# Attention and expert layer on one core: batch 0's key reads, rows of maxima, clears, and unused products on TensorE

## The edit

The first batch's keys are read back in two halves of four head pairs, each with its own semaphore. The rows of batch 0's maxima are issued ahead of batch 2's stack reads, one half by SyncE and one by ScalarE's queue. TensorE runs products of a constant tile that nothing reads: four at the start, sixteen after the projections of slot -2, three ahead of each pair of heads with maxima in slots -2 and -1. VectorE fills that tile first; the clears of the fourth ring buffer move from VectorE to GpSimd.

```diff
+        filler = sb("filler", [P, 512], BF16)
 ...
+        filler_set = sem("filler_set")
+        fourth_set = sem("fourth_set")
 ...
-        first_k_out, first_q_out, first_k_in = sem("first_k_out"), sem("first_q_out"), sem("first_k_in")
+        first_k_out, first_q_out = sem("first_k_out"), sem("first_q_out")
+        first_k_in = [sem(f"first_k_in{n}") for n in range(2)]
 ...
                 sp.wait_ge(first_k_out, 16 * PARTS)
-                for u in range(2):
-                    sp.dma_start(k_stack[b.ring][HALF * u:HALF * u + ROWS, :, :],
-                                 k_parts_dram[b.ring].rearrange("(g u) d c t -> u (d c) g t", u=2)[u]).then_inc(first_k_in, 16)
+                for n in range(2):
+                    pairs = slice(n * PAIRS // 2, (n + 1) * PAIRS // 2)
+                    for u in range(2):
+                        sp.dma_start(k_stack[b.ring][HALF * u:HALF * u + ROWS, pairs, :],
+                                     k_parts_dram[b.ring].rearrange("(g u) d c t -> u (d c) g t", u=2)[u][:, pairs, :]).then_inc(first_k_in[n], 16)
 ...
+            def row_maxima_in(b):
+                sp.wait_ge(max_rows_set, b.count(1, 1))
+                for u in range(2 if b.c else 1):
+                    sp.dma_start(q_stack[b.ring][HALF * u + ROWS:HALF * u + ROWS + 2, :, :],
+                                 max_rows[H * u:H * u + H, :]).then_inc(max_in[b.ring], 16)
+
             def slot(t):
+                if t.neg.c == 0:
+                    sp.wait_ge(v_mm, t.load.count(1, 1 - RING))
+                    load(t.load)
+                    row_maxima_in(t.neg)
                 b = t.stack
                 if b.live and b.later(RING):
 
                     sp.wait_ge(score_mm, b.count(H, H * (1 - RING)))
                 elif b.live:
-                    sp.wait_ge(k_ones, b.c + 1)
+                    if b.c < RING - 1:
+                        sp.wait_ge(k_ones, b.c + 1)
+                    else:
+                        sp.wait_ge(fourth_set, 1)
                 b = t.load
-                if b.live and b.later(3):
+                if b.live and b.later(3) and t.neg.c:
 ...
-                b = t.neg
-                if b.live:
-                    sp.wait_ge(max_rows_set, b.count(1, 1))
-                    for u in range(2):
-                        sp.dma_start(q_stack[b.ring][HALF * u + ROWS:HALF * u + ROWS + 2, :, :],
-                                     max_rows[H * u:H * u + H, :]).then_inc(max_in[b.ring], 16)
+                if t.neg.live and t.neg.c:
+                    row_maxima_in(t.neg)
 ... GpSimd, after its constants
+            r = RING - 1
+            pool.memset(k_stack[r][:].rearrange("p h t -> p (h t)").bitcast(F32), TWO_ONES).then_inc(fourth_set, 1)
+            pool.memset(v_aug[r][:], 0.0).then_inc(fourth_set, 1)
+            pool.wait_ge(fourth_set, 2)
+            for u in range(2):
+                ins = pool.memset(v_aug[r][:, :, u, :, 2 * D + u:2 * D + u + 1], 1.0)
+            ins.then_inc(fourth_set, 1)
 ... ScalarE, end of a slot
+                if t.neg.c == 0:
+                    act_e.wait_ge(max_rows_set, 1)
+                    act_e.dma_start(q_stack[0][HALF + ROWS:HALF + ROWS + 2, :, :], max_rows[H:2 * H, :]).then_inc(max_in[0], 16)
 ... TensorE
-                    pe.wait_ge(first_k_in, 32)
+                    pe.wait_ge(first_k_in[h // (H // 2)], 32)
                     pe.wait_ge(first_q_in[h // (H // 2)], 32)
 ...
+            def fill(ps, count):
+
+                for _ in range(count):
+                    pe.matmul(ps[:], filler[:, 0:P], filler[:], start=True, stop=True)
+
             def slot(t, first=0, last=PAIRS):
                 for p in range(first, last):
+                    if (t.soft.c, p) == (-4, 0):
+                        pe.wait_ge(filler_set, 1)
+                        fill(max_ps[0], 4)
+                    if (t.soft.c, p) == (-2, PE_VQ + 1):
+                        fill(max_ps[0], 16)
+                        pe.wait_ge(qk_f, 3)
+                    if t.soft.c in (-2, -1) and t.maxima(2 * p)[0].live:
+                        fill(score_ps[0], 3)
 ... VectorE
+            dve.memset(filler[:].bitcast(F32), TWO_ONES).then_inc(filler_set, 1)
             clear_keys(0)
             clear_keys(1)
             clear_values(0)
 ...
-            for r in (2, 3):
-                clear_keys(r)
-                clear_values(r)
-            dve.wait_ge(v_clear, 2 * RING)
+            clear_keys(2)
+            clear_values(2)
+            dve.wait_ge(v_clear, 2 * (RING - 1))
```

More of the change, by code:

```diff
@@ L702, in slot @@
                             act_e.wait_ge(av_mm, b.count(4, 4 * (1 - RING)))
+                        elif b.c < RING - 1:
+                            act_e.wait_ge(v_clear, 2 * (b.c + 1))
                         else:
-                            act_e.wait_ge(v_clear, 2 * (b.c + 1))
+                            act_e.wait_ge(fourth_set, 3)
                         for u in range(2):
```

## What the kernel has to compute

```python
qkv = (x @ W_qkv.T + b_qkv).reshape(B, T, H, 3 * hs)
q, k, v = qkv[..., :hs], qkv[..., hs:2 * hs], qkv[..., 2 * hs:]
att = softmax(einsum('bthd,bshd->bhts', q, k) / sqrt(hs))
x = layernorm(x + einsum('bhts,bshd->bthd', att, v).reshape(B, T, C) @ W_out.T + b_out)
x = layernorm(x + shared(x) + routed_experts(x))
```

## Baseline

| | |
|---|---|
| time, median of 3 (lowest, highest) | 765.24 us (764.53, 765.32) |
| the profiled execution's own time | 764.94 us |
| its span, first to last instruction | 763.1 us |
| busy share: PE, PEld | 97%, 70% |
| busy share: DVE, ACT, POOL | 83%, 68%, 66% |
| mean granted clock of TensorE | 0.980 |
| share of the chain that ended last: PE | 93% |

### Profiler output for the unedited kernel

How to read it: one execution, slowest core, us unless ns; L and a number is a source line. 1 busy time by engine, 2 the same in 40 slices (tenths; PEclk the granted TensorE clock), 3 DMA queues, 4 the chain that set the end, 5 groups by cost and what they waited for, 6 DMA issues and landing times.

```text
span 763.1 us, 20494 instructions
## 1 busy us (share of the span) xinstructions
PE 740.5 (97%) x7004; PEld 531.6 (70%) x7004; DVE 630.9 (83%) x1353; ACT 521.4 (68%) x1069; POOL 500.8 (66%) x714
## 2 busy tenths in 40 slices
PE   4899999999999999999999999999999999999996
PEld 2456665665666566566554788888888888888886
DVE  6889999999999999999997657988666766666676
ACT  3289899998988889898888646454454544455442
POOL 7356888878777787877624755566565655655564
PEclk8599999999999999999999999999999999999999
DMA  6667666675665556656611745454554544455440
GB/s 171 179 160 190 182 174 185 169 191 162 168 172 156 172 148 169 171 160 174 154 32 43 203 116 115 118 130 117 152 128 128 126 127 129 129 125 124 125 106 29
DMA packets 202369, 108.93 MB, mean 143 GB/s; under 512 B 10537, under 2 KB 202281, under 8 KB 202281
## 3 DMA queue, kind: packets, MB, share of 16 engines
q1 hardware_dynamic: 198560, 105.22, 52.9%
q10 hardware_dynamic: 3720, 2.57, 1.4%
HBM read 73.41 MB, written 33.82 MB: 141 GB/s over the span
## 4 chain that ended last, share of the span: by engine, by line
PE 93%; DVE 2%; DMA 1%; issue 1%; ACT 1%; POOL 1%; ACTq 0%; POOLq 0%; SPq 0%; DVEq 0%
PE bank L1037 17%; PE bank L841 16%; PE bank L810 11%; PE bank L848 9%; PE bank L849 9%; PE bank L850 9%; PE bank L826 8%; PE bank L934 3%; PE bank L904 3%; PE bank L958 2%; PE bank L965 1%; PE bank L990 1%; DVE negmax L1188 1%; PE bank L869 1%; PE bank L974 1%
## 5 line engine op out<-in xcount | busy, mean ns | idle before, releaser
L1188 DVE TENSOR_REDUCE negmax<-bank 128x2 f32<-128x512 f32 x512 | 322.9, 679 | 16.1 <-PE bank L826 13.7
L666 ACT ACTIVATE probs<-bank 128x512 f32<-128x512 f32 x512 | 294.2, 613 | 47.7 <-PE bank L810 43.8
L784 ACT ACTIVATE q_stack<-k_stack 128x512 f32<-128x512 f32 x128 | 80.8, 631 | 152.3 <-DVE k_stack L1247 152.1
L826 PE MATMUL bank<-k_stack,q_stack 48*128 48x256 bf16 x1024 | 163.5, 281 | 8.8 <-DMA q_stack<-q_parts_dram 6.1
L810 PE MATMUL bank<-q_stack,k_stack 50*128 50x256 bf16 x1024 | 157.7, 274 | 0.7 <-ACT probs L666 0.4
L1247 DVE TENSOR_TENSOR k_stack<-bank,probs 128x512 f32<-128x512 f32 x128 | 88.3, 689 | 71.0 <-PE bank L850 69.5
L841 PE MATMUL bank<-probs,v_aug 128*32 128x256 f32 x2048 | 137.6, 386 | 0.2 <-ACT attT L677 0.2
L848 PE MATMUL bank<-x_hi,hi_w 128*128 128x512 f32 x288 | 126.5, 439 | 1.3 <-DVE res L1200 0.5
L810 PEld LDWEIGHTS bank<-q_stack,k_stack 50*128 50x128 bf16 x1024 | 75.9, 95 | 72.2 <-issue 35.3
L849 PE MATMUL bank<-x_hi,lo_w 128*128 128x512 f32 x288 | 114.2, 396 | 0.0
L850 PE MATMUL bank<-x_lo,hi_w 128*128 128x512 f32 x288 | 113.7, 395 | 0.0
(11 more groups left out here) (132 smaller groups left out, 1198.2 us busy)
## 6 DMA issues: line engine op xcount, KB each, us to landing
probs<-route_dram SPq DMA_DIRECT2D x128, 256.0 KB, 5.0
k_stack<-k_parts_dram SPq DMA_DIRECT2D x64, 192.0 KB, 4.1
q_stack<-q_parts_dram SPq DMA_DIRECT2D x62, 192.0 KB, 3.4
q_parts_dram<-q_parts SPq DMA_DIRECT2D x32, 192.0 KB, 2.1
k_parts_dram<-k_parts SPq DMA_DIRECT2D x32, 192.0 KB, 2.2
k_parts_dram<-k_parts SPq DMA_DIRECT2D x32, 128.0 KB, 2.0
q_parts_dram<-q_parts SPq DMA_DIRECT2D x32, 128.0 KB, 2.1
x_sb<-x SPq DMA_DIRECT2D x32, 128.0 KB, 2.2
```

The lines of the kernel that those rows point to most:

```text
L666: nc.scalar.activation(probs[h][:], score_ps[bank(b, h)][:].rearrange("p (j t) -> p j t", j=NT), ACT.Exp).then_inc(exp_done, 1)
L784: nc.scalar.activation(act[n % DEPTH], gated[n % DEPTH] if n else up1_ps[0][:], ACT.Silu).then_inc(act_set, 1)
L826: mm = pe.matmul(max_ps[bank(b, h)][:, i * T:(i + 1) * T], q_stack[b.ring][first:last, h // 2, i * P:(i + 1) * P], k_stack[b.ring][first:l ...
L1188: nc.vector.tensor_reduce(negmax[b.ring % 2][:, :, column], max_ps[bank(b, head)][:].rearrange("p (i s) -> p i s", i=NT), AX_X, ALU.max, n ...
```

## Timing with the edit

Run time stayed within half a per cent, down by 0.4%.

The changed kernel takes 762.98 us (median of nine executions, 760.40 to 764.09) against 765.24 us: a ratio of 0.996 with a 95% interval of 0.9952 to 0.9968, that is 2.4 to 3.7 us less. The forecast of 760.0 us had the direction and too large a gain: 5.2 us against 2.4 to 3.7. The time lies 0.02 us inside the upper end of its range of 757.0 to 763.0 us.

A forecast was written before the change was run, and what follows sets the result against it. The prediction took the first 40 us to be a chain from batch 0's keys through maxima and rows to softmax, with TensorE at half clock. Gains of 0.5 + 1.6 + 1.1 + 2.2 = 5.4 us gave 760.0 us, range 757.0 to 763.0.

The forecast's parts named there:

- the 5.4 us summed: Gain expected in the first 40 us: 0.5 + 1.6 + 1.1 + 2.2 us, nearly all reaching the end.
- The clock holds from the first products to the first maxima: Before the first maxima matmul, sixteen products fill roughly 3.5 of 6.1 idle us of TensorE, keeping its granted clock up.
- The feared way to slower: Clock falls before the keys land, a ramp round takes 2.1 us instead of 1.24, end about 767 us; chance slower 0.09.
- Halved keys give 0.5 us: At batch 0's key reads, less must land before the first maxima while the same bytes follow: 0.5 us.
- VectorE sets the pace of the ramp, 1.6 us: In batch 0's maxima, TensorE's 1.1 us rounds fit under VectorE's two reductions of 0.62 us each: 1.6 us gained.
- Two queues and faster transposes bring the rows 1.1 us sooner to the shifted scores: Between batch 0's maxima and its softmax, two queues with nothing ahead give 0.8 us, faster transposes 0.3.
- Batch 0's first four pairs, 2.2 us: From 32.27 to 40.63 us, full clock leaves ScalarE's exponentials and copies binding at about 6.2 us: 2.2 us gained.
- Behind that TensorE is full, so nearly all of it reaches the end: After batch 0's first four pairs TensorE has no slack, so nearly all of 5.4 us shortens the kernel.
- One time for all executions: For the whole kernel, one time of 760.0 us was forecast, with the clock expected to hold in the ramp.

The follow-up runs named there:

- the first four experiments: Whole change without products; without DMA edits; with batch 1's rows ahead; with three products moved ahead of the transposes: 763.79, 763.64, 761.89, 762.88 us.

## Looking back

### Why the prediction had the direction, and too large a gain

The main cause of the measured 2.4 to 3.7 us is twofold, and both parts are shown. Unused products keep TensorE's clock at full level through the ramp in the traced execution: without them, all else of the change in place, it was at half from about 15 to 39 us again, VectorE's copy of batch 3's rows came 1.95 us later and the kernel took 763.79 us (ratio 0.9983 to the kernel before). And the DMA edits start the maxima earlier: with the products but the keys read whole again and batch 0's rows behind the stack reads it took 763.64 us (0.9982), the first reduction at 16.03 instead of 14.27 us. The moved clears were in both runs; alone they were not measured. That the time lies within the forecast range, by 0.02 us, is luck: of the 5.4 us summed the traced spans show 3.5, and the median execution takes longer than the traced one.

- **The clock holds from the first products to the first maxima.** Right in the trace: sixteen and three products end at 13.58 us, the matmuls follow at 13.79, and the granted clock stays at 1.00 there. The feared way to slower, products at half clock in the ramp, showed in no trace.
- **Halved keys give 0.5 us.** Mis-sized: 1.47 us (first maxima matmul 15.26 to 13.79). The prediction let the same bytes follow and left out the queries: their reads, untouched by the change and issued at nearly the same time, landed after 2.92 instead of 4.49 us, and the first maxima waited for them as well. The two more key reads also put off the writes of batch 1's key parts from 10.71 to 11.79 us; how much of the 1.47 us is due to that no run separates.
- **VectorE sets the pace of the ramp, 1.6 us.** Nearly: from the first maxima matmul to the end of the sixteenth reduction (27.85 before, 25.15 after, by the chains of waits) 12.59 fell to 11.36 us, 1.23 less.
- **Two queues and faster transposes bring the rows 1.1 us sooner to the shifted scores.** This step failed: 4.42 us from the last reduction to the first shifted scores became 4.63. Three products right behind the transposes held up the next maxima and VectorE idled 0.80 us; from there TensorE ran products and maxima without a break until the first scores at 29.78, so what came first was its own work and not the rows. With those three moved ahead of the transposes VectorE's idle was gone, and in that trace TensorE waited 1.45 us for the rows instead: ScalarE's half had gone out late, and the stack reads issued behind it were under way with it. The Trainium skill, "DMA: Bandwidth & Descriptors", section "Issuing engines are not separate DMA queues", says that DMAs issued by different engines run on the same 16 DMA engines and interleave. The trace agrees: issued at 27.38 us, with the reads from 27.75 on, that half of 8 KB kept the scores waiting until 30.55.
- **Batch 0's first four pairs, 2.2 us.** Right in size, 8.36 became 6.23 us, 2.13 less, but partly by luck. ScalarE, which was to bind, was busy for 5.06 of the 6.23 us and VectorE, with its reductions, for 6.18 (the stretch after the change: its length, then busy us of TensorE, its weight loads, VectorE, ScalarE, GpSimd):

```profile
29.78:36.01 6.23, 5.84 (x61) 3.05 (x58) 6.18 (x11) 5.06 (x12) 1.69 (x3) 1.00 1.08 262
```

- **Behind that TensorE is full, so nearly all of it reaches the end.** This failed too. At slot 0's second half the lead was 4.62 us (40.63 against 36.01), at slot 1's start 3.56 (45.73 against 42.17), and it stayed there. In the changed kernel batch 1's rows stand right behind 768 KB of batch 3's stack reads and cost TensorE 0.81 us. Put ahead of those reads, they cost nothing and slot 1 began 0.80 us earlier, but two waits, 0.43 us for GpSimd's split of the next maxima and 0.37 ahead of slot 2, took that back, and the span was the same, 759.6 us. With the rows of four batches ahead the kernel took 764.79 us, no better than before: SyncE stood waiting for rows, and the stack reads and writes behind them went out later. So the lead is cut by the order in SyncE's queue of reads, writes and rows. No run took these waits away without putting others in their place, so how much of the 4.62 us could reach the end stays open.
- **One time for all executions.** The sum of 5.4 us took the clock as held or not. The nine executions of the changed kernel spread with their mean granted clock: the three at 0.998 and 0.999 took 760.4 to 761.4 us, the five at 0.994 to 0.996 took 762.98 to 764.09. The median is 1.6 us above the traced execution. A fall of the clock in the first 40 us was traced with the three products moved, after TensorE's wait of 1.45 us from 29.1 us on; where it falls in the changed kernel itself stays open. With ScalarE's half of the rows issued in time two of five executions still listed 0.995 and 0.996. Small differences of the mean say little: in the trace with batch 1's rows ahead, at 0.997, the clock was full until TensorE's last matmul ended at 753.5 us and fell only behind it.

### What to carry to other kernels

Work without use in a wait can be worth its time when it keeps TensorE's clock up, but place it where nothing waits behind it: right behind the transposes it held up the next maxima here. A lead won in the start-up is worth no more than what the next shared queue lets through; follow the issuing engine's queue one or two rounds on before counting it to the end. A small transfer put ahead of large ones in a queue that is issued in order holds them all back until its own data are ready; look at what waits for those before moving it.

### What the runs showed of the hardware

The granted clock of the records does not always tell the pace. In the first 6 us both traces list 1.00, yet the first two matmuls of the keys take 1.19 us together and two of the same shape a little later 0.59. The four products at the start changed nothing in that, and themselves took 1.89 us, 0.47 each, where nineteen later took 4.26 us, 0.22 each (before, and then after):

```profile
3.31 1.19 PE L912 MATMUL bank<-xT_sb,wk_sb 128*128 128x256 f32 x2 [3.31 <-DMA xT_sb<-xT]
...
7.43 0.59 PE L912 MATMUL bank<-xT_sb,wk_sb 128*128 128x256 f32 x2
```

```profile
1.19 1.89 PE L905 MATMUL bank<-filler 128*128 128x512 bf16 x4 [1.19 <-DVE filler L1124]
...
3.28 1.19 PE L954 MATMUL bank<-xT_sb,wk_sb 128*128 128x256 f32 x2 [0.20 <-DMA xT_sb<-xT]
...
8.01 0.59 PE L954 MATMUL bank<-xT_sb,wk_sb 128*128 128x256 f32 x2
```

And of 26 executions of the kernel before, run beside the first four experiments, four list a mean clock of 0.998 instead of about 0.98 and still took 764.87 to 765.05 us, like the others. No trace shows which is so, a lost record or a ramp that is as long at full clock; the trace with the products and without the DMA edits, 762.13 us at 0.999, speaks for a lost record. The Trainium skill, "TensorE: Matmul & The Clock Gate", section "Seeing it yourself", says that the clock's trace events have been observed to be unreliable; these two findings agree. The duration of one and the same matmul is the better witness, and it bears the main cause out: the first shifted scores' matmul takes 0.39 us before and 0.42 without the products, and 0.27 with the whole change.
